# Sixteen homes and VectorE weighing for the last sequence, weight scales in two groups, and new instruction lists

**Profile.** The page is one execution under the profiler, slowest core; times in us unless marked ns, Lnnn a source line. Parts: engine busy times, 40 slices in busy tenths (PEclk is TensorE's granted clock), DMA queues, the critical chain, the costliest instruction groups (busy, mean ns, idle before and its releaser), DMA issues.

```text
span 1824.7 us, 47586 instructions
## 1 busy us (share of the span) xinstructions
PE 1721.2 (94%) x16710; PEld 966.9 (53%) x16710; DVE 1454.9 (80%) x4457; ACT 1312.4 (72%) x2138; POOL 1333.7 (73%) x1449
## 2 busy tenths in 40 slices
PE   5898999999999999999999999999999999999978
PEld 1455555555555555555555555555555555555543
DVE  8797878888788888878888787888878888787555
ACT  3788677776877777677776867877677776867842
POOL 2677786777778777786877778777776877777874
PEclk9999999999999999999999999999999999999989
DMA  6351644424354343444434354343445434253213
GB/s 206 82 106 38 158 99 115 115 72 123 83 136 111 94 115 76 122 106 126 104 82 116 81 136 110 105 111 78 114 106 130 105 93 120 54 136 94 78 47 100
DMA packets 180512, 190.77 MB, mean 105 GB/s; under 512 B 22450, under 2 KB 146098, under 8 KB 180018
## 3 DMA queue, kind: packets, MB, share of 16 engines
q1 hardware_dynamic: 180276, 187.73, 41.4%
HBM read 81.22 MB, written 5.24 MB: 47 GB/s over the span
## 4 chain that ended last, share of the span: by engine, by line
PE 69%; ACT 9%; POOL 8%; issue 5%; DVE 4%; SPq 2%; DMA 2%; POOLq 0%; ACTq 0%; DVEq 0%
PE bank_r L332 14%; PE bank_v L332 12%; PE bank_s L332 12%; PE bank_x L332 12%; PE bank_u L332 7%; PE bank_g L332 7%; POOL p_lo L1352 5%; PE bank_v L341 3%; ACT p_hi L709 3%; ACT p L768 2%; DMA expert_room<-comb_rows 2%; POOL expert_room L1379 2%; PE bank_x L341 1%; ACT y L722 1%; DVE max_junk L1006 1%
## 5 line engine op out<-in xcount | busy, mean ns | idle before, releaser
L1352 POOL TENSOR_TENSOR p_lo<-p,p_hi 128x1280 f16<-128x1280 f32 x256 | 670.2, 2622 | 175.8 <-ACT p_hi L709 175.8
L768 ACT ACTIVATE p<-bank_s,back 128x512 f32<-128x512 f32 (+1 forms) x768 | 456.8, 612 | 147.2 <-PE bank_s L332 87.0
L1006 DVE CUSTOM_DVE_ANT_0 max_junk<-bank_r,mask 128x384 f16<-128x384 f32 (+2 forms) x965 | 427.3, 484 | 76.9 <-PE bank_r L332 70.3
L332 PE MATMUL bank_s<-score_ops 128*128 128x512 f16 (+3 forms) x2048 | 392.3, 301 | 11.4 <-ACT p L768 10.4
L1379 POOL TENSOR_TENSOR expert_room<-expert_room 128x512 f32<-128x512 f32 x256 | 325.3, 1277 | 76.7 <-DMA expert_room<-comb_rows 49.5
L709 ACT ACTIVATE p_hi<-p 128x1280 f16<-128x1280 f32 x256 | 324.8, 1269 | 51.8 <-PE bank_v L332 33.9
L332 PE MATMUL bank_v<-v_hi,p_hi 128*128 128x65 f16 x2510 | 254.2, 194 | 23.8 <-DVE oT L1024 22.2
L332 PE MATMUL bank_x<-expert_room,wd 128*128 128x512 f32 x512 | 266.2, 612 | 3.2 <-POOL expert_room L1379 3.0
L332 PEld LDWEIGHTS bank_s<-score_ops 128*128 128x128 f16 x2048 | 167.2, 98 | 173.6 <-ACT p L768 44.3
L332 PEld LDWEIGHTS bank_v<-v_hi,p_hi 128*128 128x128 f16 x2510 | 230.0, 98 | 51.2 <-DVE oT L1024 26.8
L332 PE MATMUL bank_v<-v_lo,p_hi 128*128 128x64 f16 x2510 | 253.9, 193 | 0.0
(11 more groups left out here) (193 smaller groups left out, 3077.0 us busy)
## 6 DMA issues: line engine op xcount, KB each, us to landing
score_ops<-nat SPq DMA_DIRECT2D x768, 128.0 KB, 2.5
expert_room<-comb_rows SPq DMA_DIRECT2D x512, 128.0 KB, 2.9
xt<-in_x SPq DMA_DIRECT2D x16, 256.0 KB, 3.3
xb<-in_x SPq DMA_DIRECT2D x16, 256.0 KB, 2.9
out_y<-expert_room SPq DMA_DIRECT2D x16, 256.0 KB, 2.3
expert_room<-in_gate_up SPq DMA_DIRECT2D x1, 2048.0 KB, 10.7
score_ops<-rowmaxT SPq DMA_DIRECT2D x128, 4.0 KB
wd<-in_down SPq DMA_DIRECT2D x1, 1024.0 KB, 12.2
```

The source lines that it names most:

```text
L332: return pe.matmul(dst, lhsT, rhs, start=start, stop=stop, skip_group_check=shared)
L768: act.activation(p32[:, h % P_SLOTS, at:at + cols], bank[score_bank(h, u)][:, 0:cols], ACT.Exp, scale=back[:, SC_SCORE:SC_SCORE + 1]).then ...
L1006: done = dve.tensor_tensor_reduce(max_junk[:, k % 2, at:at + cols], bank[b][:, at:at + cols], mask[:, S - cols:S], 1.0, NEG, ALU.add, ALU. ...
L1352: pool.tensor_tensor(p_lo[:, slot, :], p32[:, slot, :], p_hi[:, slot, :], ALU.subtract).then_inc(p_lo_done, 1)
```

**Timings so far.**

- time, median of 3 runs: 1825.08 us (1825.04 to 1826.55)
- profiled execution: time, span: 1826.4 us, 1824.7 us
- TensorE matmuls busy: 1721.2 us, 94%
- VectorE busy: 1454.9 us, 80%
- ScalarE busy: 1312.4 us, 72%
- GpSimd busy: 1333.7 us, 73%

**Task.**

```python
q, k, v = (einsum('bsd,hde->bhse', x, W) for W in (Wq, Wk, Wv))
scores  = where(causal, q @ k.T / sqrt(64), -inf)
heads   = softmax(scores) @ v
y       = layernorm(x + heads @ Wo, eps=1e-3) * gamma + beta
...
top_w, top_idx = top_k(softmax(x @ gate_w.T), 8)       # 32 experts
comb = sum(one_hot(top_idx) * top_w / sum(top_w))
for e in experts:                                      # expert size 64
    g, u = split(x @ gate_up_w[e].T)
    out += (u * silu(g) @ down_w[e].T) * comb[:, e]
# both parts take layernorm(x) and are added to x
```

**Patch.** For sequence 15 the results and the spread weights of the experts get 16 homes each, in the room of `score_ops`, and VectorE multiplies them in place of GpSimd. The scales of the weights behind the first two (`WQ`, `WK`) are found in two groups, attention and experts, where before there was one. All lists of the five engines are written in a new order; the operations of the middle sequences are the same. The causal mask is made by GpSimd selects in both kernels.

```diff
+        GROUPS, EXPERT_WEIGHTS = (range(0, 2), range(2, 4), range(4, PARTS)), range(WGU, NW)
+        room = score_ops[...].bitcast(F32).rearrange("p (n s) -> p n s", n=2 * EP)
         def unit(p, j):
+            if p == B - 1:
+                return room[:, j, :]
             return su[:, j % SU_SLOTS, :]
         def weighed(p, j):
+            if p == B - 1:
+                return room[:, EP + j, :]
             return a32[:, j % RING, :]
...
             def spread_weights(p, j):
-                wait(sp, down_mm, p * EP + j - RING + 1)
+                if p < B - 1:
+                    wait(sp, down_mm, p * EP + j - RING + 1)
...
             def down_product(m, j):
-                pe.wait_ge(a32_done, m * EP + j + 1)
+                if m == B - 1:
+                    pe.wait_ge(last_weighed, j + 1)
+                else:
+                    pe.wait_ge(a32_done, m * EP + j + 1)
...
             def gate_times_tanh(p, j, b):
-                wait(dve, a32_done, p * EP + j - SU_SLOTS + 1)
+                if p < B - 1:
+                    wait(dve, a32_done, p * EP + j - SU_SLOTS + 1)
...
+            def weigh_last(p, j):
+                dve.wait_ge(su_done, p * EP + j + 1)
+                dve.wait_ge(last_spread[j], 32)
+                dve.tensor_tensor(weighed(p, j), weighed(p, j), unit(p, j), ALU.mult).then_inc(last_weighed, 1)
...
-            def scale_rest(b):
+            def scale_attention(b):
                 dve.wait_ge(w_allmaxed, 2)
-                for w in REST:
-                    dve.tensor_reduce(w_allmax[:, w:w + 1], bank[b][:, columns(w)], AX.X, ALU.max)...
...
+                dve.tensor_scalar(w_allmax[:, WV:WO + 1], bank[b][:, 0:2], 2.0 ** -100, None, ALU.max)...
+                powers(slice(WV, WO + 1), rest_scaling, 1)
                 pair_product(SC_Y, WV, WO, 1.0).then_inc(rest_scaling, 1)
-                pair_product(SC_OUT, WGU, WGU, 0.5).then_inc(rest_scaling, 1)
+            def scale_experts(b):
+                dve.wait_ge(w_allmaxed, 3)
+                for w in EXPERT_WEIGHTS:
+                    dve.tensor_reduce(w_allmax[:, w:w + 1], bank[b][...], AX.X, ALU.max)...
+                powers(slice(WGU, NW), expert_scaling, n + 1)
+                pair_product(SC_OUT, WGU, WGU, 0.5).then_inc(expert_scaling, 1)
...
 # end of TensorE's list
-            ... gate_product(15, 0, S0); gate_product(15, 1, R1); gate_product(15, 2, G); up_product(15, 0, U)
-            turn_weights(15); up_product(15, 1, S1); up_product(15, 2, U); gate_product(15, 3, S0); up_product(15, 3, S1)
-            gate_product(15, 4, R1); gate_product(15, 5, G); up_product(15, 4, U); down_product(15, 0) ...
+            ... gate_product(15, 0, S0); gate_product(15, 1, G); gate_product(15, 2, R1); gate_product(15, 3, S0)
+            up_product(15, 0, U); turn_weights(15); up_product(15, 1, S1); gate_product(15, 4, G); up_product(15, 2, U)
+            ... up_product(15, 7, S1); gate_product(15, 9, S0); down_product(15, 0) ...
```

More of the change, by code:

```diff
@@ L142, in source @@
             return unsplit(w)[:, at:at + cols]
-        REST = range(WV, NW)
-        REST_SCALED = len(REST) + 7
+        GROUPS, EXPERT_WEIGHTS = (range(0, 2), range(2, 4), range(4, PARTS)), range(WGU, NW)
+        EXPERTS_SCALED = len(EXPERT_WEIGHTS) + 6
         W_LANDED = [16] * 6
@@ L210, in layer @@
         a32_done, down_mm = sem("a32_done"), sem("down_mm")
+        last_weighed, last_spread = sem("last_weighed"), [sem(f"last_spread_{j}") for j in range(EP)]
         yT_done, yT_turned = sem("yT_done"), sem("yT_turned")
@@ L225, in spread_sem @@
         def spread_sem(p, j):
+            if p == B - 1:
+                return last_spread[j]
             return comb_spread[j % RING]
@@ L350, in take, with turn_largest, spread_largest @@
                 held[b] = done, value
[L352 to L359, removed]
+            def turn_largest(group, b):
+                parts = GROUPS[group]
+                take(b, *GROUP_TAKEN[group])
+                pe.wait_ge(w_maxed, parts[-1] + 1)
+                pe.transpose(bank[b][0:len(parts), 0:P], w_absmax[:, parts[0]:parts[-1] + 1], ident32[:, :]).then_inc(w_turned, 1)
+            def spread_largest(group, b):
+                n = len(GROUPS[group])
+                pe.wait_ge(w_diagonal_set, group + 1)
+                mm(bank[b][:, 0:n], ones[0:n, :], w_diagonal[0:n, 0:n], True, True).then_inc(w_allmaxed, 1)
             def turn_h(m, b):
@@ L524, in _ @@
[L524 to L528, removed]
@@ new lines, in _ @@
+            max_scores(0, 3, 1, R0, R1); max_scores(0, 3, 2, S0, S1); project(0, 9, G); max_scores(0, 4, 0, U, R0)
+            project(0, 10, R1); max_scores(0, 4, 1, S0, S1); max_scores(0, 4, 2, G, U); turn_maxima(0, 1, V)
+            project(0, 11, R0); max_scores(0, 5, 0, R1, S0); max_scores(0, 5, 1, S1, G); project(0, 12, U); values(0, 0, R0)
+            turn_largest(2, XB); project(0, 13, R1); max_scores(0, 5, 2, S0, S1); values(0, 1, G); spread_largest(2, XB)
+            scores(0, 0, 0); scores(0, 0, 1); scores(0, 0, 2); scores(0, 1, 0); max_scores(0, 6, 0, U, R0); values(0, 2, R1)
@@ new lines, in _ @@
+            project(0, 14, G); scores(0, 1, 1); values(0, 3, U); turn_maxima(0, 2, V); project(0, 15, R0); scores(0, 1, 2)
+            scores(0, 2, 0); max_scores(0, 6, 1, R1, G); scores(0, 2, 1); scores(0, 2, 2); max_scores(0, 6, 2, U, R0)
+            times_v(0, 0, V); values(0, 4, R1); max_scores(0, 7, 0, G, U); scores(0, 3, 0); max_scores(0, 7, 1, R0, R1)
+            scores(0, 3, 1); scores(0, 3, 2); max_scores(0, 7, 2, G, U); scores(0, 4, 0); scores(0, 4, 1); values(0, 5, R0)
+            times_v(0, 1, V); turn_maxima(0, 3, V); scores(0, 4, 2); values(0, 6, R1); turn_heads(0, 0, V); scores(0, 5, 0)
@@ new lines, in _ @@
+            times_v(0, 2, V); scores(0, 5, 1); times_v(0, 3, V); scores(0, 5, 2); turn_heads(0, 1, V); values(0, 7, G)
+            times_wo(0, 0, V); scores(0, 6, 0); turn_h(1, V); scores(0, 6, 1); project(1, 0, U); project(1, 1, R0)
+            times_v(0, 4, V); max_scores(1, 0, 0, R1, G); project(1, 2, U); scores(0, 6, 2); project(1, 3, R0)
+            scores(0, 7, 0); scores(0, 7, 1); max_scores(1, 0, 1, R1, G); scores(0, 7, 2); times_v(0, 5, V)
+            max_scores(1, 0, 2, U, R0); project(1, 4, R1); turn_heads(0, 2, V); scores(0, 8, 0); max_scores(1, 1, 0, G, U)
@@ new lines, in _ @@
+            project(1, 9, G); scores(0, 11, 1); times_v(0, 9, V); scores(0, 11, 2); max_scores(1, 3, 2, U, R0)
+            scores(0, 12, 0); turn_heads(0, 4, V); scores(0, 12, 1); max_scores(1, 4, 0, R1, G); values(1, 0, U)
+            scores(0, 12, 2); scores(0, 13, 0); project(1, 10, R0); turn_maxima(1, 1, V); max_scores(1, 4, 1, R1, G)
+            scores(0, 13, 1); project(1, 11, U); times_v(0, 10, V); max_scores(1, 4, 2, R0, R1); values(1, 1, G)
+            times_v(0, 11, V); values(1, 2, U); max_scores(1, 5, 0, R0, R1); scores(0, 13, 2); project(1, 12, G)
@@ new lines, in _ @@
+            turn_heads(0, 5, V); project(1, 13, U); scores(0, 14, 0); max_scores(1, 5, 1, R0, R1); scores(0, 14, 1)
+            times_wo(0, 2, V); max_scores(1, 5, 2, R0, R1); scores(0, 14, 2); scores(0, 15, 0); values(1, 3, R0)
+            scores(0, 15, 1); times_v(0, 12, V); max_scores(1, 6, 0, R1, R0); scores(0, 15, 2); turn_maxima(1, 2, V)
+            scores(1, 0, 0); max_scores(1, 6, 1, R1, R0); times_v(0, 13, V); scores(1, 0, 1); max_scores(1, 6, 2, R1, R0)
+            turn_heads(0, 6, V); project(1, 14, R1); project(1, 15, R0); scores(1, 0, 2); times_v(0, 14, V); scores(1, 1, 0)
@@ new lines, in _ @@
+            scores(1, 1, 1); times_v(0, 15, V); scores(1, 1, 2); max_scores(1, 7, 0, R1, R0); scores(1, 2, 0)
+            turn_heads(0, 7, V); max_scores(1, 7, 1, R1, R0); scores(1, 2, 1); times_wo(0, 3, V); max_scores(1, 7, 2, R1, R0)
+            scores(1, 2, 2); times_v(1, 0, V); scores(1, 3, 0); scores(1, 3, 1); scores(1, 3, 2); times_v(1, 1, V)
+            values(1, 4, R1); scores(1, 4, 0); turn_maxima(1, 3, V); values(1, 5, R0); values(1, 6, R1); scores(1, 4, 1)
+            turn_heads(1, 0, V); values(1, 7, R0); scores(1, 4, 2); times_v(1, 2, V); scores(1, 5, 0); turn_h2(0)
@@ new lines, in _ @@
+            scores(1, 12, 0); turn_heads(1, 4, V); project(2, 8, R1); project(2, 9, R0); scores(1, 12, 1); scores(1, 12, 2)
+            down_product(0, 5); max_scores(2, 4, 0, R1, R0); gate_product(0, 9, G); scores(1, 13, 0); down_product(0, 6)
+            max_scores(2, 4, 1, R1, R0); up_product(0, 8, U); times_v(1, 10, V); scores(1, 13, 1); max_scores(2, 4, 2, R1, R0)
+            down_product(0, 7); values(2, 0, R1); project(2, 10, R0); up_product(0, 9, U); turn_maxima(2, 1, V)
+            project(2, 11, R1); gate_product(0, 10, G); scores(1, 13, 2); times_v(1, 11, V); max_scores(2, 5, 0, R0, R1)
@@ new lines, in _ @@
+            down_product(0, 8); scores(1, 14, 0); turn_heads(1, 5, V); scores(1, 14, 1); max_scores(2, 5, 1, R0, R1)
```

(127 more changed lines are left out.)

992 lines of the change are left out of this document (427 added, 565 removed).

**After the run.** Change in run time: -0.47%.

| | before | after |
|---|---|---|
| time, median | 1825.08 us (5 runs, 1822.17 to 1826.92) | 1816.56 us (5 runs, 1816.27 to 1816.85) |
| ratio of after to before | | 0.9953 (95% interval 0.9938 to 0.9967) |
| span of the profiled execution | 1824.7 us | 1814.5 us |

The change made the kernel 8.5 us faster; the forecast was 5.6 us. The single runs of after lie within 0.6 us of each other, those of before within 4.8 us.

A forecast was written before the change was run, and what follows sets the result against it. The prediction took TensorE to bound the sequence loop and VectorE the start. It summed 1825.1 - 1 (loop) - 3 (last sequence) - 1.5 (start) = 1819.6 us, and predicted 1819.5 us, range 1810 to 1828 us.

The forecast's parts named there:

- Middle sequences: Sequence loop: bound by TensorE with the same operations in its lists, so only 1 us faster in all, several us of doubt.
- The period: Sequence loop: one period taken as 114.60 us, of which TensorE works 111.64 us.
- The last sequence: Experts after the last attention: -1.9 us, -2.0 us and +1 us, together about -3 us.
- the homes: Last sequence's experts: sixteen homes remove the 1.93 us TensorE and 2.73 us VectorE waits for releases; -1.9 us.
- VectorE's weighing: Behind the last result: a VectorE product of about 0.69 us replaces GpSimd's 2.71 us stretch; 2.0 us less.
- VectorE's crowding: Last sequence's experts: VectorE's 48 passes, 33.1 us, about as much as TensorE has; collisions cost 1 us.
- The start: Start, VectorE bound: the expert weights' scaling leaves its path to the first exponentials; -1.5 us.
- The other side: Loop: products ahead of their VectorE or ScalarE results; TensorE waits 0.5 us more in 14 periods, 7 us, giving 1827.5 us.

**Why the prediction found the direction, and missed the main cause.**

The main cause of the 8.5 us is the order of one list, that of the DMAs. For each sequence the routing weights are stored and then spread from DRAM, pair by pair of experts, for GpSimd's products. In the kernel before, the spreads of the second to fourth pair stood behind the placement of keys and queries for a later sequence. With the second and third spread put ahead of it, the input load behind all of them, and nothing else changed, the kernel before took 1819.14 us in place of 1826.25, 7.1 us less. With the last sequence's new expert stage added it took 1816.53 us; the whole change takes 1816.56. Moving the input load alone brought nothing: 1825.39 us against 1824.49. The direction was right, but most terms of the sum didn't come as forecast.

- **Middle sequences: forecast 1 us, and this step failed.** The prediction argued that the loop's lists hold the same operations, that TensorE is nearly full, and that little is to be won. It looked only at compute lists. TensorE's busy time per sequence is indeed nearly the same (105.8 to 106.7 us before, 105.9 to 106.4 after). But GpSimd waited 24.2 us in 13 places, up to 2.9 us at a time, for spread weights that the DMA list issued late. The delay reached TensorE: its matmuls waited 2.9 us for GpSimd, and its weight loads 6.2 us in 11 places. So the steps from sequence to sequence were 108.7 to 110.1 us. With early spreads alone they are 108.7 or 108.8 us, 5.7 us less over 12 steps, and both waits are gone; in the changed kernel they are 108.6 to 108.9 us, 4.8 us less. Of the 5.7 us, 3.2 are idle time and 2.4 busy time of TensorE; why its busy time fell the traces don't show. The changed kernel with the spreads late again took 1829.86 us, so the new compute lists by themselves gain nothing.
- **The period.** The prediction called a window of 114.60 us one period. It is not: between two marks on the same operation there are 108.7 to 110.1 us. A window chosen by eye hid just the unevenness that held the gain.
- **The last sequence, forecast -3 us: size right by luck, its terms not borne out.** The last expert stage alone measured -3.3 us. The prediction gave the homes 1.9 us, because TensorE stood 1.93 us for VectorE and VectorE 2.73 us for an occupied home. The second wait comes 4.8 us after the first and can't have caused it: TensorE waited for VectorE to finish with the bank `bank_u`, and VectorE had waited 2.04 us for a tanh that ScalarE made behind its copy of the routing weights. The new list makes that tanh first. Homes and new list together took TensorE's idle time in that stage from 2.76 us to 0.05 us; their shares are open, as no run had one without the other. The 2.0 us that were put on VectorE's weighing behind the last result don't show: with the homes, the new lists and GpSimd still weighing the kernel gained 2.9 us, as much as with VectorE within the intervals. From VectorE's pass for the low half of the last residual to the end that took 43.7 us, and with VectorE weighing 42.7 to 44.0 us in four kernels, against 46.5 us before. The prediction took the 2.71 us between the start of GpSimd's last product and the last down product as a wait. TensorE's timeline shows three down products in that stretch and a wait of 0.25 us:

```profile
1815.67 2.77 PE L332 MATMUL bank_x<-expert_room,wd 128*128 128x512 f32 x6
1818.70 1.12 PE L332 MATMUL bank_x<-expert_room,wd 128*128 128x512 f32 x2 [0.25 <-POOL expert_room L1379]
```

- **VectorE's crowding, +1 us: not seen.** Its 48 passes did fill it, 32.90 of 37.20 us, against 24.18 of 40.60 before, but TensorE never stood for it. A pass took 0.69 us. The Trainium skill, in "VectorE: DVE Perf Modes", section "The TRN2 errata", gives (N+151)/0.96 ns for an fp32 `tensor_tensor` add, 691 ns for 512 elements; the trace agrees for the multiplications here.
- **The start, forecast -1.5 us: not shown.** The trace of the changed kernel reaches the first mark, the first sequence's pass for the low half of its residual, 3.1 us earlier than before. But five other executions, with before's lists up to there, reached it between 164.3 and 167.4 us, where before took 167.3, and the two with the new start at 164.2 and 164.3. In the window from 60 to 80 us the mean granted clock was 0.91 in the three that took 167.3 or 167.4 us, and 1.00 in the others (164.2 to 166.0 us). The new start alone was not run, and neither were the scale groups, so what they are worth is left open. The execution with the old start, early spreads and the new last stage took 167.3 us to the mark, and the median of that kernel still has the whole gain. Between the same passes of sequences 13 and 15 the changed kernel is 1.1 us slower, and no run isolates why.
- **The other side.** The way to a slower kernel that the prediction named, 0.5 us more of TensorE's waits for VectorE or ScalarE in every sequence, did not come: the two largest went from 25.8 to 21.9 us over the middle sequences. Its 1827.5 us also needs the forecast gain at the start; with the gain at the end alone the sum is 1829.1 us, outside the stated range.

The parts add up in size, 7.1 + 3.3 = 10.4 against 9.7 us with both, and against 8.5 us for the change, within the intervals of about 2.7 us to either side.

**What to carry to other kernels.**

Read the list of the engine that issues the DMAs as closely as those that compute. Here an issue cost about 0.6 us, and a transfer that stood behind six others and their wait came 7.9 us after the one before it, with the DMA engines busy 0.42 to 0.43 of the time. Where such a list has a choice, put first what is needed first. The Trainium skill, in "DMA: Bandwidth & Descriptors", section "Rules for kernel authors", advises to issue a DMA early, compute, and wait on its semaphore late. The trace agrees: with the spreads issued ahead of the placement GpSimd waited 2.4 us for them in place of 24.2 us.

And compare repeated stages between marks on the same operation: here unequal lengths of equal work led to a late transfer. Before a gap between two rows of a chain is counted as a wait, look at what else the waiting engine did in it; before two waits are counted as one chain, look which came first.

**What the runs showed of the hardware.**

- An issue of a 128 KB DMA from SyncE took 0.60 to 0.66 us in most rows, and now and then 1.4 to 2.0 us (1.70 us at 292.23 us before, 1.50 us at 291.96 us and 2.02 us at 899.80 us after); eight of them took 4.97 us.
- The run times of some kernels spread more than those of others. The kernel before spread over 7.5 us in 18 runs (1822.20 to 1829.65), and the one with only the input load moved over 10.5 us in 10. The changed kernel spread over 0.6 us in 5 runs, and with late spreads over 3.3 us in 10. With early spreads alone it was 2.1 us in 4 runs, with early spreads and the new last stage 3.9 us in 4. The late spreads may have a part in this; no run shows it.
